# Maxima over partitions by TensorE and VectorE instead of GpSimd, and normalised rows of three tiles made sooner

## The edit

Every maximum over partitions becomes a transpose on TensorE (`max_turn`), a maximum on VectorE (`max_row`), a product that spreads the results over the partitions (`max_spread`) and a copy on VectorE (`max_all`). They use free parts of PSUM: `init_bank` is `pairs[1][:, BLK:2 * BLK]`, `m_bank` is `kvp[0]`, `vw_max_bank` is `acc[1]`. GpSimd makes an identity matrix at the start. `m_lo_and_scale` moves from heads 6 and 7 to 5 and 6, and has `max_all` behind its first chunk. `logits_of` takes a range of chunks. In the stage of values, the normalised rows of the first three tiles are made in the rounds j = 2, 4 and 6 of VectorE's and ScalarE's loops; before, two were made in rounds 3 and 5 and the third behind the loops. The order of SyncE's queue is as before.

The core of the diff:

```diff
@@ -421,12 +427,12 @@
         @block.gpsimd
         def _(pool):
             g = nc.gpsimd
+            g.memset(ident[:], 0.0).then_inc(s_ident, 1)
+            pool.wait_ge(s_ident, 1)
+            g.affine_select(out=ident[:], in_=ident[:], compare_op=ALU.not_equal, fill=1.0, base=0,
+                            pattern=[[-1, P]], channel_multiplier=1).then_inc(s_ident, 1)
             g.memset(neg_half[:], -0.5)
             g.memset(ones[:], 1.0).then_inc(s_const, 1)
-
-            def all_max(count, at, cols):
-                pool.wait_ge(s_lm, count)
-                g.partition_all_reduce(gm[:, at:at + cols], lm[:, at:at + cols], P, RMAX).then_inc(s_gm, 1)
 
             def rstd_of(n):
                 pool.wait_ge(s_mv, n + 1)
@@ -487,10 +493,6 @@
                 if l:
                     pool.wait_ge(s_xc, base)
                 g.memset(crow[:], 0.0).then_inc(s_acc0, 1)
-                if l == 0:
-                    all_max(1, 0, 5)
-                all_max(2 + 3 * l, gm_layer(l), 2)
-                all_max(3 + 3 * l, gm_layer(l) + 2, 2)
                 if l:
                     pool.wait_ge(s_ptlo, 16 * base)
                 else:
@@ -502,8 +504,6 @@
                 rstd_of(base + 1)
                 rows_lo(base + 1)
                 rstd_of(base + 2)
-                all_max(4 + 3 * l, gm_layer(l) + 4, 3)
-
                 rows_lo(base + 2)
                 rstd_of(base + 3)
                 normalise(base)
@@ -643,16 +643,12 @@
                     m_head(l, h)
                 for j in range(J):
                     kv_evict(l, 1, j)
-                    if j == 3:
-                        rows_hi(base)
-                    if j == 5:
-                        rows_hi(base + 1)
+                    if j in (2, 4, 6):
+                        rows_hi(base + j // 2 - 1)
 
                 act.wait_ge(s_vwsc, l + 1)
                 act.wait_ge(s_csum, H * (l + 1))
-                vw_hi(l, 0, 3)
-                rows_hi(base + 2)
-                vw_hi(l, 3, 8)
+                vw_hi(l, 0, 8)
                 exps(base)
                 vw_hi(l, 8, 17)
                 probs_hi(base)
@@ -737,6 +733,14 @@
                 v.tensor_tensor_reduce(qk_bias[:, 1 + h % (B - 1), GH * S:], wqv_at(h), orow, 1.0, vec[:, o:o + 1], ALU.mult, ALU.add,
                                        bq[:, h:h + 1]).then_inc(s_bq, 1)
 
+            def max_row(count, cols, bank):
+                dve.wait_ge(s_lmT, count)
+                v.tensor_reduce(lrow[0:cols, :], bank[0:cols, 0:P], AX.X, ALU.max).then_inc(s_lrow, 1)
+
+            def max_all(count, at, cols, bank):
+                dve.wait_ge(s_gmmm, count)
+                v.tensor_scalar(gm[:, at:at + cols], bank[:, P:P + cols], 1.0, None, ALU.mult).then_inc(s_gm, 1)
+
             def m_max(l, grp):
                 dve.wait_ge(s_mag, mags[0])
                 at = gm_layer(l) + 2 * grp
@@ -913,10 +918,13 @@
             for k, (o, n) in enumerate(((V_LNS, C), (V_LAYER + V_LNS, C), (V_MLP_S, C), (V_MLP_O, C), (V_BFC1, FC))):
                 last = v.tensor_reduce(lm[:, k:k + 1], vec[:, o:o + n], AX.X, ALU.max, apply_absolute_value=True)
             last.then_inc(s_lm, 1)
-            dve.wait_ge(s_gm, 1)
-            v.tensor_scalar(bound[:, 1:3], gm[:, 0:2], float(K), None, ALU.mult)
-            link(v.scalar_tensor_tensor(bound[:, 3:4], gm[:, 2:3], LN_MAX, gm[:, 3:4], ALU.mult, ALU.add))
-            power(bound[:, 3:4], UP_H)
+
+            def input_bounds():
+                max_all(1, 0, 5, init_bank)
+                dve.wait_ge(s_gm, 1)
+                v.tensor_scalar(bound[:, 1:3], gm[:, 0:2], float(K), None, ALU.mult)
+                link(v.scalar_tensor_tensor(bound[:, 3:4], gm[:, 2:3], LN_MAX, gm[:, 3:4], ALU.mult, ALU.add))
+                power(bound[:, 3:4], UP_H)
 
             for l in range(LAYERS):
                 base = T * l
@@ -926,25 +934,34 @@
                         probs_lo(base - 1)
                         tile_out(base - 2)
                     wq_mag(l, j)
+                    if j == 5:
+                        max_row(2 + 3 * l, 2, init_bank)
                     if j < J - 1:
                         offset_bias(l, 2 * j)
                         offset_bias(l, 2 * j + 1)
                     k_mag(l, j)
                     if l and j == 3:
                         tile_out(base - 1)
+                    if l == 0 and j == 0:
+                        max_row(1, 5, init_bank)
+                    if l == 0 and j == 2:
+                        input_bounds()
                     if j == J // 2 - 1:
                         m_max(l, 0)
                     if j == J - 2:
+                        max_all(2 + 3 * l, gm_layer(l), 2, init_bank)
                         m_scale(l, 0)
                 m_max(l, 1)
                 for h in range(H):
                     if h < 2:
                         m_lo(l, h)
                         offset_bias(l, H - 2 + h)
-                    elif h == GH - 2:
+                    elif h == GH - 3:
                         m_lo_and_scale(l, h, 1)
-                    elif h != GH - 1:
+                    elif h != GH - 2:
                         m_lo(l, h)
+                    if h == 2:
+                        max_row(3 + 3 * l, 2, m_bank)
                     if h == 3:
                         look_mag(l, 0)
                     if h % 2 and h > GH:
@@ -952,12 +969,9 @@
                 for j in range(J):
                     if j == 1:
                         row_stats(base)
-                    if j == 3:
-                        norm_rows(base)
-                        row_stats(base + 1)
-                    if j == 5:
-                        norm_rows(base + 1)
-                        row_stats(base + 2)
+                    if j in (2, 4, 6):
+                        norm_rows(base + j // 2 - 1)
+                        row_stats(base + j // 2)
                     dve.wait_ge(s_wo[j], 16 * (l + 1))
                     magnitude(mx[:, 1, 2 * j:2 * j + 2], vreg[:, 2:4, j, :])
                     for n in range(M_LOOKS + 2 * j, min(M_LOOKS + 2 * j + 2, FC)):
@@ -971,14 +985,14 @@
                 v.tensor_reduce(lm[:, at + 1:at + 2], mx[:, 1], AX.X, ALU.max)
                 v.tensor_reduce(lm[:, at + 2:at + 3], mw[:], AX.X, ALU.max).then_inc(s_lm, 1)
                 tile_logits(base, 0)
-                norm_rows(base + 2)
+                max_row(4 + 3 * l, 3, vw_max_bank)
+                max_all(4 + 3 * l, at, 3, vw_max_bank)
                 dve.wait_ge(s_gm, 4 + 3 * l)
                 link(v.tensor_scalar(bound[:, 0:1], gm[:, at:at + 1], gm[:, at + 1:at + 2], float(K), ALU.mult, ALU.mult))
                 power(bound[:, 0:1], UP_VW)
                 v.tensor_scalar(dn_vw[:], dn[:, UP_VW:UP_VW + 1], 1.0 / TOP, None, ALU.mult).then_inc(s_vwsc, 1)
                 dve.wait_ge(s_vwsc, l + 1)
                 tile_logits(base, 1)
-                row_stats(base + 3)
                 vw_lo(l, 0, 5)
                 tile_maxima(base)
                 vw_lo(l, 5, 7)
@@ -1087,8 +1101,19 @@
         def _(pe):
             t_ = nc.tensor
 
+            def max_turn(count, at, cols, bank):
+                pe.wait_ge(s_lm, count)
+                t_.transpose(bank[0:cols, 0:P], lm[:, at:at + cols], ident[:]).then_inc(s_lmT, 1)
+
+            def max_spread(count, cols, bank):
+                pe.wait_ge(s_lrow, count)
+                t_.matmul(bank[:, P:P + cols], lrow[0:cols, :].to_broadcast([cols, P]), ident[0:cols, 0:cols],
+                          start=True, stop=True).then_inc(s_gmmm, 1)
+
             def kv_pair(l, phase, j):
                 u = pair_no(l, phase, j)
+                if phase and j == 0:
+                    pe.wait_ge(s_gm, 3 + 3 * l)
                 if u:
                     pe.wait_ge((s_wv if phase else s_wk)[j], 16 * (l + 1) - (16 if phase == 0 and j == 0 else 0))
                 if u >= 2:
@@ -1119,6 +1144,8 @@
                 if h < 2 and l:
                     pe.wait_ge(s_ls, 2 * T * l)
                 for c in range(C):
+                    if h == 1 and c == 2:
+                        pe.wait_ge(s_gm, 2 + 3 * l)
                     if h >= 2:
                         pe.wait_ge(s_mlo, 2 * (n - 2) + c // 2 + 1)
                     last = t_.matmul(pairs[h % 2][:, c * BS:(c + 1) * BS], wqv_at(h)[:, c * P:(c + 1) * P], k_at(h),
@@ -1131,6 +1158,8 @@
                     if b == 0:
                         pe.wait_ge(s_wo[j], 16 * (l + 1))
                         pe.wait_ge(s_kv, pair_no(l, 1, j) + 1)
+                    if k == 3:
+                        pe.wait_ge(s_gm, 4 + 3 * l)
                     if k >= VW_BANKS:
                         pe.wait_ge(s_vlo, B * J * l + k - VW_BANKS + 1)
                     elif k < 2:
@@ -1230,11 +1260,34 @@
                     if l and j == 2:
                         attend(base - 1)
                     kv_pair(l, 0, j)
+                    if l == 0 and j == 1:
```

(54 more changed lines are left out.)

## The computation

```python
B, Q, S, D, H, K, F = 4, 512, 64, 512, 16, 128, 2048
for layer in (1, 2):
    h = layer_norm(x)
    q, k, v = h @ wq + bq, ctx @ wk + bk, ctx @ wv + bv     # 16 heads of 128
    k, v = concat(k, bias_k), concat(v, bias_v)             # 65 keys
    x = x + softmax(q @ k.T / sqrt(K)) @ v @ wo + bo
h = layer_norm(x)
y = x + gelu(h @ w_fc1 + b_fc1) @ w_fc2 + b_fc2
```

## Where the time went without the edit

| | |
|---|---|
| time, median of 3 runs | 928.03 us (925.29 to 928.81) |
| profiled execution: time / span | 927.87 us / 926.1 us |
| TensorE busy | 907.2 us (98%) |
| VectorE / ScalarE / GpSimd busy | 596.6 / 384.3 / 375.7 us |
| chain that ended last | TensorE 71%, issue 9%, VectorE 8%, DMA 5%, GpSimd 4%, ScalarE 2% |

### One profiled run, no edit

One profiled execution on the slowest core, in us unless ns is written; L12 is line 12 of the kernel. 1 busy time (PEld: TensorE's weight loads), 2 busy tenths in 40 slices (PEclk: granted clock), 3 DMA queues, 4 the chain that ended last, 5 costly groups with the idle time before them and its releaser, 6 DMA issues.

```text
span 926.1 us, 12065 instructions
## 1 busy us (share of the span) xinstructions
PE 907.2 (98%) x4164; PEld 477.9 (52%) x4164; DVE 596.6 (64%) x987; ACT 384.3 (41%) x1012; POOL 375.7 (41%) x399
## 2 busy tenths in 40 slices
PE   8999899999999999999999999999999999999998
PEld 7788434444445788833444444444444444444443
DVE  4988778887775888878888886666542243232112
ACT  2483276465554176257465555543212111111111
POOL 0095124555541049110746774165635335341111
PEclk9999999999999999999999999999999999999999
DMA  9936323445877614512345486701010111001001
GB/s 325 341 111 187 98 68 91 76 85 114 174 182 213 216 58 142 155 23 32 72 78 105 82 193 164 234 16 20 12 58 12 23 45 24 12 12 47 1 1 45
DMA packets 147521, 91.34 MB, mean 99 GB/s; under 512 B 120450, under 2 KB 121090, under 8 KB 146436
## 3 DMA queue, kind: packets, MB, share of 16 engines
q1 hardware_dynamic: 146884, 89.94, 37.6%
q10 hardware_dynamic: 576, 0.62, 0.2%
HBM read 56.99 MB, written 4.19 MB: 66 GB/s over the span
## 4 chain that ended last, share of the span: by engine, by line
PE 71%; issue 9%; DVE 8%; DMA 5%; POOL 4%; ACT 2%; ACTq 0%; SPq 0%; DVEq 0%; POOLq 0%
PE kvp L1202 17%; PE pair L1217 17%; PE acc L1187 14%; PE pair L1166 13%; PE pair L1124 6%; PE kvp L1104 3%; DMA ls<-w_dram 3%; DVE mx L722 3%; POOL x L462 2%; PE acc L1116 1%; ACT ls L623 1%; DVE mw L811 1%; DVE qk_bias L737 1%; DMA hT<-xs 1%; POOL ls L472 1%
## 5 line engine op out<-in xcount | busy, mean ns | idle before, releaser
L1048 DVE SCALAR_TENSOR_TENSOR qk_bias<-qk_bias,up 128x512 f16<-128x512 f32 x64 | 72.9, 1138 | 192.0 <-POOL qk_bias L544 192.0
L1217 PE MATMUL pair<-mreg,qk_bias 128*128 128x512 f16 x768 | 176.1, 379 | 0.1
L1166 PE MATMUL pair<-mreg,hT 128*128 128x512 f16 x768 | 171.4, 379 | 2.6 <-DMA hT<-xs 2.6
L688 ACT ACTIVATE qk_bias<-kvp,vec,dn_f 128x512 f32<-128x512 f32 x64 | 49.7, 776 | 209.6 <-PE kvp L1202 209.2
L1202 PE MATMUL kvp<-mreg,vreg 128*128 128x512 f16 x576 | 132.1, 379 | 0.0
L623 ACT ACTIVATE ls<-ls,ntop 128x64 f32<-128x64 f32 x512 | 125.2, 333 | 0.0
L1166 PEld LDWEIGHTS pair<-mreg,hT 128*128 128x128 f16 x768 | 74.5, 98 | 96.8 <-DMA hT<-xs 4.4
L1217 PEld LDWEIGHTS pair<-mreg,qk_bias 128*128 128x128 f16 x768 | 74.9, 98 | 91.3 <-DVE qk_bias L1048 1.4
L1187 PE MATMUL acc<-vreg,pt_hi 128*128 128x512 f16 x512 | 115.7, 379 | 0.8 <-DMA pt_hi<-ph 0.8
L544 POOL TENSOR_SCALAR qk_bias<-qk_bias,up 128x512 f16<-128x512 f32 x64 | 45.6, 712 | 165.5 <-ACT qk_bias L688 165.1
L1202 PEld LDWEIGHTS kvp<-mreg,vreg 128*128 128x128 f16 x576 | 56.4, 98 | 68.0
(11 more groups left out here) (111 smaller groups left out, 1199.9 us busy)
## 6 DMA issues: line engine op xcount, KB each, us to landing
vreg<-weights_dram SPq DMA_DIRECT2D x48, 512.0 KB, 6.3
ls<-w_dram SPq DMA_DIRECT2D x32, 256.0 KB, 3.0
mreg<-weights_dram SPq DMA_DIRECT2D x15, 512.0 KB, 5.6
x<-x_dram SPq DMA_DIRECT2D x4, 1024.0 KB, 5.8
vreg<-w_dram SPq DMA_DIRECT2D x4, 1024.0 KB, 5.4
mreg<-w_dram SPq DMA_DIRECT2D x4, 1024.0 KB, 6.9
y_dram<-x SPq DMA_DIRECT2D x16, 256.0 KB, 2.1
qk_bias<-rows_dram SPq DMA_DIRECT2D x2, 256.0 KB, 5.9
```

The source lines that it names most:

```text
L688: a.activation(g32[:, f % 2], kvp[f % 2][:], ACT.Gelu, scale=dn_f[:, 0:1], bias=vec[:, o:o + 1]).then_inc(s_gelu, 1)
L1048: v.scalar_tensor_tensor(gh[:, slot, 1], g32[:, slot], up[:, UP_G:UP_G + 1], gh[:, slot, 0], ALU.mult, ALU.subtract).then_inc(s_g, 1)
L1166: last = t_.matmul(pairs[slot][:, grp * BLK:(grp + 1) * BLK], hT[:, slot, half * C + c, :], m16[:, grp * GH:(grp + 1) * GH, b, c, mhalf, : ...
L1217: last = t_.matmul(pairs[q // 2][:, (q % 2) * BLK:(q % 2 + 1) * BLK], gh[:, f % 2, half, q * P:(q + 1) * P], w[:, whalf], start=(f == 0 an ...
```

## A guess before measuring

TensorE, back to back outside short stalls, was taken to set the end; -2.3 + 2.0 - 7.2 + 10.2 + 3.4 = +6.1 us gave 934 us, range 929 to 940, slower by over 0.5% at 0.64.

## On the chip

New time over old: 1.0117, so slower.

The changed kernel took 938.42 us (median of 4 runs, 937.83 to 938.84) against 926.83 us for the kernel before in the same comparison: 11.6 us slower, a ratio of 1.0117 with a 95% interval of [1.0092, 1.0141]. Its profiled execution has a span of 936.5 us, 10.4 us over that of before.

What follows compares the result with a forecast made beforehand.

Steps and rivals of the forecast that it cites:

- A new stall of 5.1 us in each layer: Stages of values: TensorE ends its seventh pair at 95.3, waits to about 100.4 for `kv_evict` 5; +10.2 in all.
- the transpose hardly moves: Stage of values: the first tile's transpose, issued at 94.83 behind the last `look` load, lets ScalarE past at 98.47, hardly moving.
- A dip of the clock behind each: Stages of values: if a lower granted clock follows each new TensorE stall, +3.4 us.
- The slow reduction goes: Stages of values: waits of 3.23 and 2.29 us and a clock dip of about 1.7 us go; -7.2.
- The first layer's scores gain 2.3 us: First layer's scores: VectorE starts at about 8 us, not 13.5; the 2.11 us `mreg` wait and small followers go, about -2.3.
- Turns and spreads cost 0.2 us each: On TensorE: fourteen added turns and spreads, each two short passes, by estimate 0.2 us; +2.8 in all.
- 0.8 us of it vanish in the start: Start of the kernel: about 0.8 of the turns' and spreads' +2.8 us vanishes, as the start waits for loads.

## Review

### Why the prediction was right, and where its sizes were off

**The main cause** of the 11.6 us is that the second tile's rows were put on ScalarE in front of the eviction of the sixth pair, while they need the first tile's transpose, which SyncE issues only behind its last load of a part of the MLP weights. ScalarE runs its list in order, so the eviction waits too, and the eighth pair on TensorE waits for its bank: 4.61 us in the first layer and 5.16 us in the second, and the pair then runs at a granted clock of 0.67 and 0.68 (5.38 and 5.26 us where a pair takes 3.47 us at full clock). Together the two stages of eight pairs grew by 13.5 us. With the rows put back and the new maxima kept, the kernel took 928.06 us, and 927.21 us before the change; with the rows moved alone it took 935.31 us. With the rows of the first two tiles still early and the third tile's back behind the loops, issuing that one transpose three loads earlier made 928.57 us of 939.23 us.

The Trainium skill says of these queues, in "Perfetto Trace Analysis" (Tensor Engine Instruction), that ScalarE, VectorE and GpSimd are strictly first in, first out. The trace agrees: the sixth pair had ended on TensorE at about 92.7 us (71.79 + 24.34 x 6/7), and its eviction came at 99.77 us, right behind the row instruction that had held ScalarE idle for 9.13 us.

Point by point:

- *A new stall of 5.1 us in each layer, +10.2, as an eviction more stands behind the transpose.* Right, in place and size: 4.61 and 5.16 us, 9.8 together; the first layer's eighth pair started at 100.74 us, forecast at about 100.4. That the transpose hardly moves held too: it was issued at 95.80, 94.83 before. The 0.97 us are the change's own, as VectorE now makes the second tile's rows ahead of the maximum for which the last load waits (begun at 94.72 us, 93.75 before).
- *A dip of the clock behind each, +3.4, put with an "if".* Right: the eight pairs grew by 13.5 us, so 3.7 us on top of the waits.
- *The slow reduction goes, with the waits behind it and the first layer's dip, -7.2.* Right in sum, partly by luck: the stretch from the first logits to the second tile's became 4.62 and 1.98 us shorter, 6.6 in all. But it isn't the new maxima's gain. With them alone and the rows where they were, the same stretches became only 3.5 and 0.3 us shorter, as waits of 0.95 and 1.55 us in front of the transpose of the maxima took the place of the old ones; with the rows moved alone and the old reduction kept, they became 5.1 and 2.5 us shorter. The stall in front of the eighth pair hides the maxima, fast or slow.
- *The first layer's scores gain 2.3 us, because VectorE starts at 8 us.* This term was mis-sized. VectorE got its first weights only at 10.75 us (14.67 before), after a wait of 2.38 us for their load, and then spent 2.1 us in its third round on the input bounds that it had done ahead of the loop before. The scale that it makes of the maxima began at 35.14 us, 36.33 before: 1.2 us sooner. The wait of 2.11 us on `mreg` did go, but one of 0.59 us came later, and the sixteen heads became shorter by 0.56 us only (36.48, 37.04 before); a turn and a spread on TensorE are in that.
- *Turns and spreads cost 0.2 us each, and 0.8 us of it vanish in the start.* The price was right: on TensorE a turn takes 0.11 us from start to start and a spread 0.31. Nothing vanished: the first layer's first eight pairs took 31.24 us, 29.88 before.
- *The second layer's scores had no term of their own but the turns'.* They grew by 2.58 us. Their sixteen heads took 36.50 us, 34.53 before, of which a turn and a spread explain 0.42 and a wait for VectorE's `mreg` 0.72; where the rest comes from was not looked into. VectorE's added steps there were left out of the sum.

So the direction and the mechanism were right, and the stages of scores, forecast as a gain of 1.1 us (-2.3, and ten of the fourteen turns and spreads less 0.8), cost 3.4 us instead. These 4.5 us are the miss between the sum of +6.1 and the +10.4 us of the spans, as all else came within 0.2 us: 1.4 in the first layer's first pairs, 1.3 in its heads, 1.8 in the second layer. That is why the measured time lies toward the upper end of the range. With the maxima moved alone the same losses, +3.3 us in its profiled execution, and its gain of 3.8 us behind the pairs about cancel: 928.06 us against 927.21.

That the third tile's rows cost something too was not in the prediction and not visible in the change's trace, as TensorE was held up before. It came out once the transpose was issued early: VectorE then did 1.4 us of rows in front of the maxima, TensorE waited 3.25 us for them in the first layer (1.31 us with those rows behind the loops), and the clock fell to 0.50 behind that; 935.02 us, and 928.57 with those rows behind the loops.

### What to carry to other kernels

Before work is moved up in an engine's list, look at what it waits for and when that comes: if the releaser is bound by another queue's order (here a transpose behind the loads), the work starts no sooner, and everything that now stands behind it in the list waits too. Read the row of the old wait: an instruction that already sat idle 5.71 us for a DMA has no slack to be moved into. And when one wait is taken away, look for the next on the same cause: making ScalarE's part of those rows one eviction later let the eight pairs run through, but the third tile's rows on VectorE, which also wait for that transpose, then held the maxima, and TensorE waited 5.36 us for those (939.34 us). With the rows early, only the transpose issued sooner freed both, and the time came back to 928.57 us only with the third tile's rows put back as well. Nothing tried was faster than the kernel before.

### What the runs showed of the hardware that had not been expected

A wait of TensorE can cost more than its length, since the clock may fall behind it. After waits of 0.95 and 1.31 us in front of the transpose of the maxima the next six float16 products took 1.46 us, and the granted clock behind the second of these waits was 1.00. After 3.25 us six of them took 2.77 us at a granted clock of 0.50, which is the lower of the two levels, 1.2 GHz. A wait of 2.29 us in the kernel before left the clock at full, and one of 3.23 us did not (0.59 in the 4 us behind it). In the 2.77 us the products started 0.43 us apart (105.71, 106.14, 106.56, 106.99 us); at full clock, where 12 of them took 2.75 us and 24 took 5.34, one more cost 0.216 us. The Trainium skill, in "TensorE: Matmul & The Clock Gate" (Wait — 56ns, not 53.3ns?), gives 427 ns for a product of 512 columns at the lower level and 216 ns at the higher one; the trace agrees with both.

How much the clock falls can differ between executions of one kernel. Of ten executions with the early transpose and the third tile's rows in round 6, the four of 930.65 to 933.66 us had a mean granted clock of 0.998 to 1.000, the six of 934.90 to 936.70 us one of 0.994 to 0.996. Only the one of 934.90 us was profiled, so where the others kept their clock isn't shown.
